# PSUM in attention: three banks for the ring of maxima scores and four for the scores, in place of four and three

**Profiler page.** How to read it: one execution, slowest core, us unless ns; L and a number is a source line. 1 busy time by engine, 2 the same in 40 slices (tenths; PEclk the granted TensorE clock), 3 DMA queues, 4 the chain that set the end, 5 groups by cost and what they waited for, 6 DMA issues and landing times. The chain is left out here.

```text
span 546.6 us, 8992 instructions
## 1 busy us (share of the span) xinstructions
PE 493.0 (90%) x2297; PEld 260.7 (48%) x2298; DVE 378.5 (69%) x950; ACT 242.0 (44%) x504; POOL 132.1 (24%) x153
## 2 busy tenths in 40 slices
PE   3999589999999999999999999899999999999920
PEld 2545223223322332233445655467777777777710
DVE  6956599999899989986539583256556655565516
ACT  2575457776567666766433322223332333232300
POOL 5465222421010101100000577202222222222210
PEclk9999889999999999999889999999999999999975
DMA  8889632343232322200029985212222122221139
GB/s 263 193 247 208 225 101 68 86 102 86 69 69 70 68 69 69 70 2 1 1 68 361 320 278 162 68 41 58 59 72 63 58 58 68 67 58 58 58 128 352
DMA packets 45935, 61.80 MB, mean 113 GB/s; under 512 B 9354, under 2 KB 39027, under 8 KB 45907
## 3 DMA queue, kind: packets, MB, share of 16 engines
q1 hardware_dynamic: 42498, 52.09, 34.8%
q0 software_dynamic: 3408, 9.38, 4.5%
HBM read 41.56 MB, written 19.76 MB: 112 GB/s over the span
## 5 line engine op out<-in xcount | busy, mean ns | idle before, releaser
L950 DVE TENSOR_REDUCE nmax<-ps 128x1 f32<-128x512 f32 x256 | 161.5, 673 | 16.6 <-PE ps L1396 16.0
L758 ACT ACTIVATE arena<-ps 128x512 f32<-128x512 f32 x256 | 134.2, 601 | 75.1 <-PE ps L1496 74.6
L1614 PE MATMUL ps<-arena,work 128*128 x312 | 105.2, 460 | 0.0
L1396 PE MATMUL ps<-arena 112*128 112x512 bf16 x256 | 97.1, 388 | 3.9 <-DVE nmax L950 3.8
L1496 PE MATMUL ps<-arena 114*128 114x512 bf16 x256 | 97.1, 389 | 2.0 <-ACT arena L758 1.9
L673 POOL DMA_INDIRECT results<-work,token x39 | 37.2, 955 | 142.1 <-DVE work L1297 142.1
L1420 PE MATMUL ps<-arena 128*32 128x512 f32 x512 | 69.9, 619 | 1.0 <-ACT arena L758 1.0
L1614 PEld LDWEIGHTS ps<-arena,work 128*128 128x128 f32 x312 | 54.7, 190 | 20.8 <-issue 2.5
L1496 PEld LDWEIGHTS ps<-arena 114*128 114x128 bf16 x256 | 24.8, 99 | 77.3 <-ACT arena L758 42.5
L1631 PE MATMUL ps<-arena,work 128*128 (+1 forms) x234 | 57.0, 379 | 0.7 <-ACT work L831 0.7
L824 ACT ACTIVATE work<-work 128x352 f32<-128x352 f32 x39 | 19.4, 497 | 73.6 <-DVE work L1280 73.6
(11 more groups left out here) (157 smaller groups left out, 558.1 us busy)
## 6 DMA issues: line engine op xcount, KB each, us to landing
arena<-q_parts SPq DMA_DIRECT2D x32, 192.0 KB, 3.8
arena<-k_parts SPq DMA_DIRECT2D x32, 192.0 KB, 4.1
arena<-in_L_ffn_w SPq DMA_DIRECT2D x16, 352.0 KB
work<-slot_rows SPq DMA_DIRECT2D x39, 130.0 KB, 2.3
arena<-results SPq DMA_DIRECT2D x8, 512.0 KB, 6.9
arena<-in_L_ffn_b SPq DMA_DIRECT2D x2, 1408.0 KB
xres<-in_x SPq DMA_DIRECT2D x4, 512.0 KB, 7.5
work<-in_ctx SPq DMA_DIRECT2D x4, 512.0 KB, 6.6
```

The lines of the kernel that those rows point to most:

```text
L758: act.activation(probs[:, GH * ((TB * i + t) % PROB_TILES) + j, :], ps[:, s2_bank(i, n), :], ACT.Exp, scale=SCALE).then_inc(s_exp, 1)
L950: dve.tensor_reduce(nmax[:, par, u:u + 1], ps[:, BR + bank, :], AX_X, ALU.max, negate=True).then_inc(s_rc, 1)
L1396: pe.matmul(ps[:, BR + bank, :], q_st[0:SR, slot_, j, P * c:P * c + P], k_st[0:SR, slot_, j, :], start=True, stop=True).then_inc(s_rp, 1)
L1614: ins = pe.matmul(ps[:, 1 + 2 * par + half, 0:F], xbT[:, par, k, :], w13_sb[:, ex, k, F * half:F * half + F], start=(k == 0), stop=(k == K ...
```

**Starting point.**

| what | value |
|---|---|
| median of 3 runs | 546.25 us |
| profiled execution, its own time | 548.32 us |
| its span in the trace | 546.6 us |
| busy in the span: TensorE, VectorE, ScalarE | 90%, 69%, 44% |
| stretch 160 to 190 us (attention): TensorE, VectorE, ScalarE busy | 29.14, 29.15, 20.55 of 30 us |
| granted TensorE clock in that stretch | 1.00 |

**Reference program.**

```python
# x, ctx: (4, 512, 256) f32
def attention(q, k, v, Wq, bq, Wo, bo):          # q = layernorm(x), k = v = ctx
    proj = lambda x: split_heads(x @ Wq + bq)    # (B, 16, 512, 16)
    qh, kh, vh = proj(q), proj(k), proj(v)
    scores = einsum('bhsd,bhtd->bhst', qh, kh) / sqrt(16)
    out = einsum('bhst,bhtd->bhsd', softmax(scores), vh)
    return merge_heads(out) @ Wo + bo
x = x + attention(layernorm(x), ctx, ctx, Wq, bq, Wo, bo)
x = x + experts(layernorm(x))                    # after attention
```

**Change tried.** The seven banks that the two share are split anew; the ring gets banks 0 to 2 and the scores banks 3 to 6. Nothing is computed otherwise, and no instruction is added or taken away; the bank numbers and the values of the two waits follow.

```diff
-        RING, BR, BS2, S2_BANKS, BPV = 4, 0, 4, 3, 7
+        RING, BR, BS2, S2_BANKS, BPV = 3, 0, 3, 4, 7
```

**Predicted.** TensorE's in-order queue bounds the kernel, with VectorE nearly as full, so neither catches up lost time. Losses of 5.2 us less 0.2 us of gain make 5.0 us, so 551.3 us, range 547.4 to 556.5.

**After the run.** The kernel now needs 0.99% more time.

The kernel with three banks for the ring and four for the scores takes 551.5 us (median of 4 runs, 550.41 to 553.55) where the kernel before takes 546.39 us (4 runs, 545.44 to 547.08). The ratio is 1.0099, 95% interval 1.0063 to 1.0135: about 5.1 us slower, and by the interval anything from 3.4 to 7.4 us. The profiled execution took 550.41 us, with a span of 548.7 us in the trace, granted clock 0.973.

What follows compares the result with a forecast made beforehand.

Steps and rivals of the forecast that it cites:

- Main cause: TensorE's in-order queue: a ring unit now needs the unit three places back drained, not four; losses together 5.2 us.
- The first kind of group: First group of each batch, second of batch 0: eighth maxima matmul starts later; five at 0.35 us, 1.8 us.
- The groups with the projection: Three groups with output projection: second projection waits for the reduction ending at 190.19; 0.5 us each, 1.5 us.
- The later groups: Six later groups, where VectorE also has the normalisation and sets the pace: about 0.15 us each, 0.9 us lost.
- The first 32 maxima tiles: First 32 maxima tiles, whose matmuls stand between projections: about 1 us lost.
- The gain: Fourth scores bank: at most the 2.0 us of idle time before scores matmuls, probably near nothing; 0.2 us counted.
- The sum: All terms together: 5.2 us lost less 0.2 us gained, 5.0 us slower.

**Why the prediction was right, and where its sum was not.**

The forecast was 551.3 us and the kernel takes 551.5. The direction and the mechanism were foreseen; that the number fits so well is luck, for the loss was put at 5.2 us and is 8.73, the gain at 0.2 us and is 3.65, and the two errors cancelled.

**Main cause, right in kind.** The kernel is slower because a unit of the maxima ring now waits for the unit three places back on VectorE, at the head of TensorE's in-order queue, and everything behind it waits as well. A kernel with a ring of three and the scores left at three banks (one bank unused) took 1.0144 of the time of before, and the stretch in which TensorE works with the ring was 183.79 us, as with the full change (183.72), against 174.99 before. Of these 8.73 us, about 5.5 stand in the three groups with the output projection. The Trainium skill, "PSUM — Partial Sum Buffer", section "Engine vs sequencer instructions", says that matmuls start and complete in program order. The traces agree: where a projection waits until 198.52 us, the weighted sum, which needs nothing of it, starts at 199.55, 1.03 us behind it; where the weighted sum is put first, it starts 0.31 us behind the last maxima matmul.

**The first kind of group, right.** The forecast put 0.35 us on a group without output projection, because the eighth maxima matmul has to wait for the copy of the transposed maxima. The distances of the transpositions in the first batch grew from 11.63-11.65 us to 11.85-11.98, by 0.21 to 0.33 us. Turning the copy ahead of the reading of the weighted sum brought them down to 11.72 to 11.75 us, level with a ring of four in the same order.

**The groups with the projection: the step that failed.** The forecast said 0.5 us a group, from the second projection alone. They cost 1.8 us each (the third 1.9): the two distances over such a group grew from 12.51 to 13.24 and from 14.51 to 15.90 us, 2.12 together, less 0.32 that is the plain group's. All four key tiles pay: the second grew by 0.60 us (4.23 to 4.83), near the forecast, and each of the other three, which the forecast left out, by 0.40. Each projection now has to wait for the reduction of the second maxima tile of its own key tile, where it had the first one (in the second key tile the transposed maxima) to wait for; VectorE starts on those only after TensorE's long stretch (it sat idle 0.98 us), so that reduction has just ended when the projection could go. In a key tile the projection starts 0.54 us behind the last maxima matmul and not 0.22, and the tile takes 4.11 us and not 3.72. With the weighted sum put before the projection, which fills that wait, the changed kernel's tile was 3.80 us and its stretch with the ring 3.68 us shorter; the same turn in the kernel before made it 1.67 us longer. Compared in this order, a ring of three makes such a group only 0.35 us longer than a ring of four, in place of 1.8.

**The later groups.** The forecast had 0.15 us for each of the six where VectorE was held to set the pace. The two of the first batch have no normalisation and lost 0.33 and 0.32 us like the others; in the next two batches it was 0.23 and 0.32. Together that is 1.7 us where 0.9 was forecast. No run takes these last apart: turning the copy left them at 0.23 and 0.28.

**The first 32 maxima tiles: not seen.** 1 us was forecast, from no row. The first transposition of the step loop stood at 76.59 us before and 76.07 after, and in the eight profiles of this study it lies between 75.0 and 79.0 us, with rings of three at both ends. Here a microsecond can't be told.

**The gain: the second step that failed.** The forecast took the 2.0 us of idle time before the scores matmuls as the most that a fourth bank could give, and put down 0.2. It gave 3.65 us (28.86 against 25.21 at full clock). All of it is in the last two groups, where no maxima matmuls stand between the scores matmuls: four of them, 0.22 us apart, outrun exponentials of 0.60 us, and with three banks the fourth waits. With the ring left at four and a fourth bank used from there on, the kernel was faster than before, ratio 0.9929 (0.9907 to 0.995). The row misled twice. Its 2.0 us is a sum over 256 matmuls, but all of it stood in the eight key tiles without maxima, so it says nothing on the other 56. And an idle time counts from the drawn end of the matmul ahead, 0.38 us after its start, while the next could go after 0.22: a shown wait of 0.32 us lost 0.48. The Trainium skill, "Perfetto Trace Analysis", section "Tensor Engine Instruction (MATMUL, LD_WEIGHTS)", calls TensorE's end times estimates. No trace here can check an end; they show that matmuls drawn 0.38 us long start 0.22 us apart.

**The sum.** Forecast: 5.2 us lost, 0.2 gained. Measured: 8.73 lost, 3.65 gained, 5.08 in all. By the forecast's own terms, the five groups of the first kind lost 1.5 us (forecast 1.8), the three with the projection 5.5 (1.5), the six later ones 1.7 (0.9), and the 1 us of the first 32 maxima tiles was not seen. By cause, turning the weighted sum ahead of the projection took 5.35 us out of the distance between the two rings, turning the copy ahead of the reading 1.22 us; about 2.2 us is not assigned by any run, and the two turns were not tried together.

**What to carry to other kernels.**

With an in-order engine in front of a ring of buffers, walk through the ring unit by unit and ask of each what the unit one place nearer will be, in every kind of step. The costly unit here was the projection, and most of its loss stood in key tiles where nothing had waited before. Look for stages in which one user of a shared memory rests: this kernel gained 0.7% by lending the ring's bank to the scores only in its last two groups. And price a wait of matmuls by the distance of their starts, not by the idle time shown.

**What was not expected of the hardware.**

- The granted clock fell for a while in the last two groups of two of the four kernels with three scores banks throughout (before, and before with the projection last; a weighted sum took 1.94 us in place of 1.06 in the one), and in none of the four others. It cost before's profile 2.28 us, nearly half of the net effect that was to be explained. What made it fall is open. From 260 to 268 us TensorE was busy 7.36 of 8 us at 1.00, and then the clock fell; in the kernel before with the copy first it was busy 7.36 of 8 us there too, and the clock stayed at 1.00 from 268 to 284 us. It fell in none of the four kernels that use a fourth scores bank in the last two groups. If that is no accident, the bank is worth more than 3.65 us in some runs, which was not tested.
- An output projection costs more behind a weighted sum than behind a maxima matmul: its second matmul starts 0.32 us behind its first and not 0.22. That made the turned order 0.09 us a key tile dearer. A weighted sum starts 0.31 us behind the matmul ahead of it in either order, be that a bf16 maxima matmul or the last f32 matmul of a projection.
- The time to the step loop varied by 4 us between profiles (75.0 to 79.0 us for the same transposition) whatever the ring was; the granted clock between 60 and 76 us was anywhere from 0.54 to 0.79.
